# A gather of table rows in 4 KB pieces and six slots, in place of 8 KB pieces and three

## The chip, the core and the metric

The kernel runs on one core of a Trainium2 chip. The time is that of the device in microseconds (us), from three runs before the change. The core has a matrix engine (TensorE, PE in the rows), a vector engine (VectorE, DVE), a scalar engine (ScalarE, ACT), GpSimd (POOL) and a queue engine (SyncE, SP). Transfers that SP or GpSimd issue run on 16 DMA engines. Lines such as L607 are lines of the kernel.

## What is computed

```python
base = x @ W_base.T + b_base            # x: 2048 x 1024, W_base: 1024 x 1024
a = x @ A.T                             # A: 16 x 1024, so a has 16 values of r per sample
Bu = B_user[user_indices]               # B_user: 1250 x 1024 x 16
Bi = B_item[item_indices]               # B_item: 1250 x 1024 x 16
user_part = einsum('bor,br->bo', Bu, a)
item_part = einsum('bor,br->bo', Bi, a)
common_part = a @ W_common.T
return base + 2.0 * (user_part + item_part + common_part)
```

All is float32. Indices run from 1 to nearly 10,000 but the tables have 1250 rows, so an index past the end reads the last row. About seven samples in eight do that for each table. For these the last row stands in SBUF and TensorE multiplies it. The others need a table row of their own.

## The kernel before

**Base product.** The 2048 samples are 16 tiles of 128, two tiles a block: blocks u = 0 to 7. TensorE has each factor split in a high and a low part, so each tile takes 8 steps k of `x_hi*w_hi`, `x_hi*w_lo`, `x_lo*w_hi` (L869 to L871) into one of three PSUM tiles. A block's `x` comes in two DMA loads from SP (L232), which reuse four buffers: the load of block u waits until the tiles of block u - 4 are done, and on SP it stands behind the stores of `out` (L239). ScalarE makes `x_hi` (L391) from each half and VectorE makes `x_lo` (L524, `make_x_lo(u, h)`) from that. TensorE starts a block with `rank_a(u)` (L823, L824), 16 small matmuls that give `a` for the block. It waits there for both halves of `x_lo`.

**Rows of their own.** The samples that need a row are packed, by a rank worked out on the chip, into six sets of at most 128 entries, one entry per partition. Sets 0 to 3 take six tiles of one table each; sets 4 and 5 take two tiles of both tables. TensorE packs each set's row numbers and values of `a` into PSUM (`pack_entries`), VectorE writes them out as `fetch`, `to_row`/`entry_sample` and `a_entry` (`take_entries`, L549 to L568).

**Gathers.** The table is laid out so that a row has 16 values of r, each with 1024 floats (4 KB). GpSimd issues indirect DMAs (`gather`, L326). Each takes `RB` = 2 values of r for the 128 entries of a set, 8 KB a partition, into one of `SLOTS` = 3 slots of `rows`. A set has `CHUNKS` = 8 gathers. Entries that are absent skip the transfer. Gather n waits until VectorE has used slot n - 3 (`rows_used`). A set's first gather also waits for `fetch_ready`.

**Products.** VectorE's `row_products(s, chunks)` multiplies each value's 1024 floats by the entry's value of `a` and sums into `acc` (L606 for the first value of a set, L607 for the 15 others). There are three `acc` buffers, so sets 3, 4 and 5 reuse those of 0, 1 and 2. Sets 0 to 3 are added to the stored output in HBM by an accumulating indirect DMA from GpSimd (`add_to_out`, L340), each in its fixed place among the gathers. Sets 4 and 5 go through TensorE: ScalarE and VectorE split `acc` (`make_acc_hi` L434, `make_acc_lo` L626) and TensorE adds them to the last tiles through a selection matrix (`selected`, L934, L935). If a set had more than 128 entries, a further loop would run; it does not with these inputs.

**Order.** Each engine's order is written out by hand; engines run their own queue in order. On VectorE `make_x_lo`, `take_a`, `take_entries` and the products of the sets stand interleaved. `make_x_lo(6, 0)` stands behind the first two chunks of set 2, one more chunk follows, then `make_x_lo(6, 1)`; `make_x_lo(7, 0)` and `(7, 1)` stand in the same places of set 3. `make_x_lo(5, .)` stands around the second chunk of set 1.

Of the kernel before, what the change touches and what calls it, by code (L numbers as in the profile page):

```python
# [19 lines left out]
RING = 4  # L20
LOW_RING = 3
AFTER = 4
# [9 lines left out]
ACC_OF = (0, 1, 2, 0, 1, 2)  # L32
ACCS = 3

RB = 2
CHUNKS = R // RB
CHUNK = RB * OUT_F
SLOTS = 3
TABLE_CHUNKS = TABLES * ROWS * CHUNKS
ABSENT = float(1 << 19)  # L40
INFO = 2 + 2 * R
# [37 lines left out]
def rec_kernel(nc, idx, x_t, w_t, a_t, bias, common_t, table, out):  # L79
    f32, f32r, i32, bf16 = mybir.dt.float32, mybir.dt.float32r, mybir.dt.int32, mybir.dt.bfloat16  # L80
# [4 lines left out]
    with ctx:  # L85
        def sb(name, shape, dt=f32):
            return ctx.enter_context(nc.sbuf_tensor(name, shape, dt))

        def two(name, shape):


            size = 4
            for n in shape[1:]:
                size *= n
            at, _ = nc.bump_sbuf(size)
            return (nc.alloc_sbuf_tensor_at(name + "_raw", shape, f32, offset=at),
                    nc.alloc_sbuf_tensor_at(name, shape, f32r, offset=at))
# [4 lines left out]
        def sem(name):  # L102
            return ctx.enter_context(nc.semaphore(name))

        x_raw, x_lo = two("x_lo", [P, RING, KC, US])
# [6 lines left out]

        rows = sb("rows", [P, SLOTS, CHUNK])
        a_raw = sb("a_raw", [P, KC, R])
# [45 lines left out]
        over_set = sb("over_set", [P, SETS, SETC])  # L160
        over = sb("over", [P, COLS])
        over_chunk = sb("over_chunk", [P, COLS])
        over_fetch_all = x_raw[:, (AFTER + 1) % RING, 0, :].bitcast(i32).rearrange("p (c k) -> p c k", k=CHUNKS)
        over_fetch = sb("over_fetch", [P, TABLES, CHUNKS], i32)
        over_a = sb("over_a", [P, TABLES, R])

# [13 lines left out]
        last_loaded, left_loaded = sem("last_loaded"), sem("left_loaded")  # L180
        gathered = [sem(f"gathered{i}") for i in range(SLOTS)]
        stored = [sem(f"stored{i}") for i in range(2)]
# [107 lines left out]
        def _(pool):  # L290
# [29 lines left out]
            def gather(s, chunks):  # L320
                pool.wait_ge(fetch_ready, s + 1)
                for c in chunks:
                    n = s * CHUNKS + c
                    if n >= SLOTS:
                        pool.wait_ge(rows_used, n - SLOTS + 1)
                    pool.indirect_dma_start(  # L326
                        out=rows[:, n % SLOTS, :], out_offset=None, in_=table_chunks,
                        in_offset=bass.IndirectOffsetOnAxis(ap=fetch[:, s, c:c + 1], axis=0),
                        bounds_check=TABLE_CHUNKS - 1, oob_is_err=False).then_inc(gathered[n % SLOTS], 16)

            def add_to_out(s):

                pool.wait_ge(rows_used, (s + 1) * CHUNKS)
                pool.wait_ge(bank_b_taken, turn_b(f"rows{s}" if s < 2 else f"ent{s}") + 1)
                t = cols_of(s)[-1][0]
                pool.wait_ge(stored[t % 2], stored_by(t))
                pool.wait_ge(stored[(t - 1) % 2], stored_by(t - 1))
                if s >= 1:
                    pool.wait_ge(added, 16 * s)
                pool.indirect_dma_start(  # L340
                    out=out, out_offset=bass.IndirectOffsetOnAxis(ap=to_row[:, s:s + 1], axis=0),
                    in_=acc[:, ACC_OF[s], :], in_offset=None, compute_op=ALU.add).then_inc(added, 16)
# [1 line left out]
            pool.wait_ge(w_loaded[KC - 1], 16)  # L344
            gather(0, range(0, CHUNKS))
            gather(1, range(0, CHUNKS))
            gather(2, range(0, 5))
            add_to_out(0)
            gather(2, range(5, CHUNKS))
            add_to_out(1)  # L350
            gather(3, range(0, CHUNKS))
            gather(4, range(0, CHUNKS))
            gather(5, range(0, 1))
            add_to_out(2)
            gather(5, range(1, 4))
            add_to_out(3)
            gather(5, range(4, CHUNKS))

            pool.wait_ge(longest_ready, 1)
            pool.wait_ge(added, 16 * ADDED)  # L360
# [152 lines left out]
        def _(dve):  # L513
            steps = [0]

            def link(ins):

                steps[0] += 1
                ins.then_inc(dve_step, 1)
                dve.wait_ge(dve_step, steps[0])  # L520

            def make_x_lo(u, h):
                dve.wait_ge(x_hi_done, piece_no(u, h) + 1)
                dve.tensor_tensor(x_piece(x_lo, u, h), x_piece(x_raw, u, h), x_piece(x_hi, u, h).bitcast(f32),  # L524
                                  ALU.subtract).then_inc(x_lo_done, 1)
# [34 lines left out]
            def take_entries(s):  # L560
                dve.wait_ge(bank_b_filled, turn_b(f"ent{s}") + 1)
                if s >= 2:
                    take_rows(s)
                dve.tensor_reduce(a_entry[:, s, :], entry_ps[:, 2:INFO].rearrange("p (h r) -> p r h", h=2),
                                  axis=AX.X, op=ALU.add).then_inc(bank_b_taken, 1)
                dve.wait_ge(bank_b_taken, turn_b(f"ent{s}") + 1)
                if s >= ADDED:
                    dve.tensor_scalar(select[:, s - ADDED, :], count[:, :], entry_sample[:, s - ADDED:s - ADDED + 1], None,  # L568
                                      ALU.is_equal).then_inc(select_ready, 1)
# [33 lines left out]
            def multiply_rows(to, rows_r, a_r, start):  # L603

                if start:
                    return dve.tensor_scalar(to, rows_r, a_r, None, ALU.mult)  # L606
                return dve.scalar_tensor_tensor(to, rows_r, a_r, to, ALU.mult, ALU.add)  # L607

            def row_products(s, chunks):
                to = acc[:, ACC_OF[s], :]  # L610
                for c in chunks:
                    n = s * CHUNKS + c
                    if c == 0 and s >= ACCS:
                        dve.wait_ge(added, 16 * (s - ACCS + 1))
                    dve.wait_ge(gathered[n % SLOTS], 16 * (n // SLOTS + 1))
                    for j in range(RB):
                        r = c * RB + j
                        ins = multiply_rows(to, rows[:, n % SLOTS, j * OUT_F:(j + 1) * OUT_F], a_entry[:, s, r:r + 1], r == 0)
                        if j < RB - 1:
                            link(ins)  # L620
                    ins.then_inc(rows_used, 1)
                    dve.wait_ge(rows_used, n + 1)
# [73 lines left out]
            take_entries(0)  # L696
            make_x_lo(3, 0)
            make_x_lo(3, 1)
            row_products(0, range(0, 1))
            take_entries(1)  # L700
            row_products(0, range(1, 3))
            make_onehot(2)
            take_a(3)
            row_products(0, range(3, 4))
            make_x_lo(4, 0)
            row_products(0, range(4, 5))
            make_x_lo(4, 1)
            row_products(0, range(5, CHUNKS))
            take_a(4)
            row_products(1, range(0, 1))  # L710
            make_x_lo(5, 0)
            row_products(1, range(1, 2))
            make_x_lo(5, 1)
            row_products(1, range(2, 4))
            make_onehot(3)
            take_a(5)
            row_products(1, range(4, 7))
            take_entries(2)
            row_products(1, range(7, CHUNKS))
            take_entries(3)  # L720
            make_onehot(4)
            row_products(2, range(0, 2))
            make_x_lo(6, 0)
            row_products(2, range(2, 3))
            make_x_lo(6, 1)
            row_products(2, range(3, 5))
            take_a(6)
            row_products(2, range(5, CHUNKS))
            take_entries(4)
            make_onehot(5)  # L730
            row_products(3, range(0, 2))
            make_x_lo(7, 0)
            row_products(3, range(2, 3))
            make_x_lo(7, 1)
            row_products(3, range(3, 6))
            take_a(7)
            row_products(3, range(6, CHUNKS))
            row_products(4, range(0, 2))
            take_entries(5)
            row_products(4, range(2, CHUNKS))  # L740
            row_products(5, range(0, 1))
            make_acc_lo(4)
            row_products(5, range(1, CHUNKS))
            make_acc_lo(5)

            link(dve.tensor_reduce(longest[:, :], total[:, :], axis=AX.X, op=ALU.max))
# [2 lines left out]
            with dve.If(dve.value_load(longest_i[0:1, 0:1], min_val=0, max_val=SETC * P) > P):  # L749
# [14 lines left out]
                with dve.Fori(0, TILES) as t:  # L764
# [15 lines left out]
                    for n in range(TABLES * CHUNKS):  # L780
                        tab, c = divmod(n, CHUNKS)
                        dve.wait_ge(over_gathered[n % 2], t * (16 * TABLES * CHUNKS // 2) + 16 * (n // 2 + 1))
                        for j in range(RB):
                            r = c * RB + j
# [280 lines left out]
```

## Time and profile before

| | |
|---|---|
| time, median of 3 runs | 267.58 us (265.22 to 269.27) |
| the profiled execution's own time | 265.61 us |
| its span, first to last instruction | 264.0 us |
| mean granted clock of TensorE | 0.954 of full |
| PE busy | 225.5 us (85%), 1067 matmuls |
| DVE busy | 173.7 us (66%), 222 instructions |
| POOL busy | 71.5 us (27%), 76 instructions |
| ACT busy | 55.1 us (21%), 81 instructions |
| DMA | 56.35 MB in 14382 packets, mean 213 GB/s |

Busy time alone names no bound. What matters is what TensorE, the engine on which the work ends, waits for, and what holds up that. The engine columns of a view give busy time; a bracket behind a row gives the idle time of the engine just before it and what ended it. A granted clock of 1.00 is 2.4 GHz, 0.50 is 1.2 GHz.

### The profile page before, as it was taken

Reading aid. Unit: us, or ns where it says so; the run is one execution under the profiler, and the core shown is the slowest. Engines: PE = TensorE matmul, PEld = TensorE weight load, DVE = VectorE, ACT = ScalarE, POOL = GpSimd, SP = SyncE. Lnnn points to the kernel's source line nnn. Section 1 sums busy time; section 2 is a strip of 40 time slices with the busy share of each in tenths; the row PEclk is TensorE's granted clock in tenths of the full one; section 3 lists DMA queues with packets and bytes.
Section 4 is the critical chain, followed back from the end, with each engine's and each line's share of the span. In section 5 each row is a group of like instructions: output and inputs, shape, how many; then the busy total and the mean of one; then the engine's idle time right before and its main releaser. Section 6 shows DMA issues by size and latency. Waiting matters only on the chain.

```text
span 264.0 us, 2856 instructions
## 1 busy us (share of the span) xinstructions
PE 225.5 (85%) x1067; PEld 179.0 (68%) x1067; DVE 173.7 (66%) x222; ACT 55.1 (21%) x81; POOL 71.5 (27%) x76
## 2 busy tenths in 40 slices
PE   0999769999999909999469996499999999999960
PEld 0787546878777707788347784377887788788850
DVE  4891473296694878767977938889696829477200
ACT  4661261701420230113100203001010301100300
POOL 4001400024043224033536412243233436420000
PEclk9999999999999986999859999599999999999997
DMA  6999940537468554477798995766454575752030
GB/s 210 379 413 285 375 202 1 177 143 220 184 178 328 189 235 142 155 268 297 264 241 277 260 396 210 264 211 260 175 207 178 195 171 160 216 232 77 6 153 2
DMA packets 14382, 56.35 MB, mean 213 GB/s; under 512 B 4077, under 2 KB 4205, under 8 KB 10421
## 3 DMA queue, kind: packets, MB, share of 16 engines
q0 software_dynamic: 7488, 34.44, 40.2%
q1 hardware_dynamic: 6880, 21.73, 22.5%
q8 instruction: 8, 0.13, 0.2%
q14 instruction: 6, 0.05, 0.1%
HBM read 63.67 MB, written 10.49 MB: 281 GB/s over the span
## 4 chain that ended last, share of the span: by engine, by line
PE 65%; DMA 15%; DVE 12%; issue 2%; ACT 2%; SPq 0%; POOLq 0%; DVEq 0%
PE main_ps L869 15%; PE main_ps L870 14%; PE main_ps L871 14%; DMA rows<-table,fetch 13%; DVE acc_lo_raw L607 7%; PE ps_a L823 3%; PE main_ps L895 3%; PE ps_a L824 3%; PE main_ps L899 3%; PE main_ps L923 3%; PE main_ps L903 3%; DVE x_lo L524 2%; DMA w_lo_raw<-w_t 1%; PE main_ps L916 1%; PE ps_b L840 1%
## 5 line engine op out<-in xcount | busy, mean ns | idle before, releaser
L607 DVE SCALAR_TENSOR_TENSOR acc_lo_raw<-rows,a_entry,acc_lo_raw 128x1024 f32<-128x1024 f32 x90 | 115.6, 1284 | 25.9 <-DMA rows<-table,fetch 23.8
L326 POOL DMA_INDIRECT rows<-table,fetch x48 | 61.2, 1275 | 161.2 <-DVE acc_lo_raw L607 130.1
L869 PE MATMUL main_ps<-w_hi,x_hi 128*128 128x512 f32 x224 | 89.2, 398 | 0.0
L870 PE MATMUL main_ps<-w_lo,x_hi 128*128 128x512 f32 x224 | 87.6, 391 | 0.0
L871 PE MATMUL main_ps<-w_hi,x_lo 128*128 128x512 f32 x224 | 87.5, 391 | 0.0
L871 PEld LDWEIGHTS main_ps<-w_hi,x_lo 128*128 128x128 f32 x224 | 42.2, 188 | 9.2
L869 PEld LDWEIGHTS main_ps<-w_hi,x_hi 128*128 128x128 f32 x224 | 42.3, 189 | 8.6
L870 PEld LDWEIGHTS main_ps<-w_lo,x_hi 128*128 128x128 f32 x224 | 42.2, 189 | 8.1
L823 PE MATMUL ps_a<-x_hi,a_hl 128*32 128x256 f32 x64 | 19.1, 326 | 18.6 <-DVE x_lo L524 18.6
L424 ACT ACTIVATE out_sb<-main_ps 128x1024 f32<-128x1024 f32 x15 | 15.2, 1021 | 54.9 <-PE main_ps L871 33.3
L823 PEld LDWEIGHTS ps_a<-x_hi,a_hl 128*32 128x32 f32 x64 | 8.3, 129 | 22.1 <-DVE x_lo L524 19.7
L524 DVE TENSOR_TENSOR x_lo<-x_lo_raw,x_hi 128x1024 fp32r<-128x1024 f32 (+1 forms) x18 | 19.7, 1104 | 2.4 <-ACT x_hi L391 2.1
L391 ACT ACTIVATE x_hi<-x_lo_raw 128x1024 fp32r<-128x1024 f32 (+1 forms) x18 | 16.8, 956 | 16.9 <-DMA x_lo_raw<-x_t 16.9
L824 PE MATMUL ps_a<-x_lo,a_hl 128*16 128x256 f32 x64 | 18.9, 323 | 0.0
L529 DVE TENSOR_TENSOR w_lo<-w_lo_raw,w_hi 128x1024 fp32r<-128x1024 f32 x8 | 9.8, 1222 | 8.7 <-issue 5.6
L895 PE MATMUL main_ps<-w_hi,x_hi 128*128 128x512 f32 x32 | 9.9, 435 | 5.9 <-ACT w_hi L395 5.0
L401 ACT ACTIVATE at_sb<-ps_a 32x256 f32<-32x256 f32 x8 | 3.0, 374 | 55.3 <-PE ps_a L824 55.3
L575 DVE TENSOR_REDUCE a_all<-ps_b 128x32 f32<-128x64 f32 x8 | 1.8, 225 | 16.6 <-PE ps_b L832 16.5
L895 PEld LDWEIGHTS main_ps<-w_hi,x_hi 128*128 128x128 f32 x32 | 6.1, 205 | 7.5 <-issue 6.5
L606 DVE TENSOR_SCALAR acc_lo_raw<-rows,a_entry 128x1024 f32<-128x1024 f32 x6 | 4.5, 750 | 8.6 <-DMA out<-acc_lo_raw,to_row 6.3
L923 PE MATMUL main_ps<-last_w,low_t 128*128 128x512 f32 x32 | 9.6, 422 | 0.0
L899 PE MATMUL main_ps<-w_hi,x_lo 128*128 128x512 f32 x32 | 9.4, 420 | 0.0
(89 smaller groups left out, 135.9 us busy)
## 6 DMA issues: line engine op xcount, KB each, us to landing
out<-out_sb SPq DMA_DIRECT2D x15, 512.0 KB, 4.1
x_lo_raw<-x_t SPq DMA_DIRECT2D x14, 512.0 KB, 9.1
w_lo_raw<-w_t SPq DMA_DIRECT2D x8, 512.0 KB, 8.1
x_lo_raw<-x_t SPq DMA_DIRECT2D x4, 256.0 KB, 5.1
rows<-table,fetch POOLq DMA_INDIRECT x48, 7.0
out<-out_sb SPq DMA_DIRECT2D x2, 256.0 KB, 2.4
out_sb<-table SPq DMA_DIRECT2D x6, 64.0 KB
out_sb<-common_t SPq DMA_DIRECT2D x2, 64.0 KB
```

The source lines that it names most:

```text
L326: pool.indirect_dma_start(out=rows[:, n % SLOTS, :], out_offset=None, in_=table_chunks, in_offset=bass.IndirectOffsetOnAxis(ap=fetch[:, s, ...
L391: act.activation(x_piece(x_hi, u, h), x_piece(x_raw, u, h), ACT.Copy).then_inc(x_hi_done, 1)
L524: dve.tensor_tensor(x_piece(x_lo, u, h), x_piece(x_raw, u, h), x_piece(x_hi, u, h).bitcast(f32), ALU.subtract).then_inc(x_lo_done, 1)
L607: return dve.scalar_tensor_tensor(to, rows_r, a_r, to, ALU.mult, ALU.add)
L823: pe.matmul(at_ps, a_hl[:, k, :], x_hi[:, u % RING, k, :], start=(k == 0), stop=False)
L824: done = pe.matmul(at_ps[0:R, :], a_hl[:, k, 0:R], x_lo[:, u % RING, k, :], start=False, stop=(k == KC - 1))
L869: pe.matmul(to, x_hi[:, u % RING, k, x], w_hi[:, k, o], start=start, stop=False)
L870: pe.matmul(to, x_hi[:, u % RING, k, x], w_lo[:, k, o], start=False, stop=False)
L871: return pe.matmul(to, x_lo[:, u % RING, k, x], w_hi[:, k, o], start=False, stop=stop)
L895: pe.matmul(main(t, half), x_hi[:, 0, k, x[t]], w_hi[:, k, o[half]], start=(k == 0), stop=False)
L899: pe.matmul(main(t, half), x_lo[:, 0, k, x[t]], w_hi[:, k, o[half]], start=False, stop=False)
L923: done = pe.matmul(main(t, half), low_t[:, u % LOW_RING, j * P:(j + 1) * P], last_w[:, half * BANK:(half + 1) * BANK], start=False, stop=stop)
```

## The change

A gather takes one value of r (4 KB a partition) in place of two (8 KB). There are six slots in place of three, so `rows` keeps its size. A set now has 16 gathers, each waits for the product six values back, and a value's slot comes free after its own product. All places in the hand-written orders are doubled, so that each instruction stands behind the same value of r as before. `fetch` has 16 columns per set in place of 8, and the loop that does not run takes a larger scratch for it.

```diff
-RB = 2
+RB = 1
 CHUNKS = R // RB
 CHUNK = RB * OUT_F
-SLOTS = 3
+SLOTS = 6
...
-            gather(2, range(0, 5))
+            gather(2, range(0, 10))
             add_to_out(0)
-            gather(2, range(5, CHUNKS))
+            gather(2, range(10, CHUNKS))
             add_to_out(1)
             gather(3, range(0, CHUNKS))
             gather(4, range(0, CHUNKS))
-            gather(5, range(0, 1))
+            gather(5, range(0, 2))
             add_to_out(2)
-            gather(5, range(1, 4))
+            gather(5, range(2, 8))
             add_to_out(3)
-            gather(5, range(4, CHUNKS))
+            gather(5, range(8, CHUNKS))
...
-            row_products(2, range(0, 2))
+            row_products(2, range(0, 4))
             make_x_lo(6, 0)
-            row_products(2, range(2, 3))
+            row_products(2, range(4, 6))
             make_x_lo(6, 1)
...
-            row_products(3, range(0, 2))
+            row_products(3, range(0, 4))
             make_x_lo(7, 0)
-            row_products(3, range(2, 3))
+            row_products(3, range(4, 6))
             make_x_lo(7, 1)
```

On GpSimd the order is this, from the end of the constants to the last gather, with the rows of before marked - and those of the change marked +. `rows` are the slots, `table` and `fetch` the source and the row numbers, `out<-acc_lo_raw` an add to the output, and x21 means 21 in a row:

```order
 L318 MEMSET minus 17x1 x4
-L326 DMA rows<-table,fetch 128x2048 x21
+L326 DMA rows<-table,fetch 128x1024 x42
 L340 DMA out<-acc_lo_raw,to_row 2048x1024
-L326 DMA rows<-table,fetch 128x2048 x3
+L326 DMA rows<-table,fetch 128x1024 x6
 L340 DMA out<-acc_lo_raw,to_row 2048x1024
-L326 DMA rows<-table,fetch 128x2048 x17
+L326 DMA rows<-table,fetch 128x1024 x34
 L340 DMA out<-acc_lo_raw,to_row 2048x1024
```

Nothing moved past anything else: the adds stand behind the same values, and each gather of before became two.

On VectorE, from `take_entries(2)` to the products of set 2, the same kind of piece:

```order
 L607 SCALAR_TENSOR_TENSOR acc_lo_raw<-rows,a_entry,acc_lo_raw 128x1024 x6
-L549 TENSOR_SCALAR fetch<-chunk_no,ps_b 128x8
-L552 CAST to_row<-ps_b 128x1
-L564 TENSOR_REDUCE a_entry<-ps_b 128x16
-L607 SCALAR_TENSOR_TENSOR acc_lo_raw<-rows,a_entry,acc_lo_raw 128x1024 x2
-L549 TENSOR_SCALAR fetch<-chunk_no,ps_b 128x8
+L549 TENSOR_SCALAR fetch<-chunk_no,ps_b 128x16
+L552 CAST to_row<-ps_b 128x1
+L564 TENSOR_REDUCE a_entry<-ps_b 128x16
+L607 SCALAR_TENSOR_TENSOR acc_lo_raw<-rows,a_entry,acc_lo_raw 128x1024 x2
+L549 TENSOR_SCALAR fetch<-chunk_no,ps_b 128x16
```

The products and their places are the same; only the width of `fetch` differs. TensorE's order is the same in all its rows.

## Rows read from the trace of the kernel before

**Rows 1.** Costliest groups, whole kernel: line, engine, operation, count | busy, mean ns | idle before, releaser.

```profile
L607 DVE SCALAR_TENSOR_TENSOR acc_lo_raw<-rows,a_entry,acc_lo_raw 128x1024 f32<-128x1024 f32 x90 | 115.6, 1284 | 25.9 <-DMA rows<-table,fetch 23.8
L326 POOL DMA_INDIRECT rows<-table,fetch x48 | 61.2, 1275 | 161.2 <-DVE acc_lo_raw L607 130.1
```

**Rows 2.** Waits, whole kernel: who waited for whom: us in total, times, longest.

```profile
PE ps_a L823 <- DVE x_lo L524: 18.6, 3, 6.6
```

**Rows 3.** Timeline of TensorE: start us, duration, instruction, [idle before <- releaser].

```profile
98.77 0.42 PE L823 MATMUL ps_a<-x_hi,a_hl 128*32 128x256 f32 x1 [6.63 <-DVE x_lo L524]
...
134.31 0.42 PE L823 MATMUL ps_a<-x_hi,a_hl 128*32 128x256 f32 x1 [5.88 <-DVE x_lo L524]
...
168.50 0.42 PE L823 MATMUL ps_a<-x_hi,a_hl 128*32 128x256 f32 x1 [6.08 <-DVE x_lo L524]
```

**Rows 4.** Instructions of the tile rows: duration ns min/median/max, and landing times of its transfers.

```profile
L326 POOL DMA_INDIRECT rows<-table,fetch x48: 989/1334/1822, 25.6 to 235.6; - x48
...
DMA to landing us min/median/max: 5.6/7.0/10.4
```

**Rows 5.** Chain of waits that ended last, pieces in order: start us, duration, what.

```profile
111.85 8.49 DMA rows<-table,fetch
...
149.62 0.73 issue
150.34 10.37 DMA rows<-table,fetch
...
247.90 0.24 PE main_ps L934
...
255.26 0.60 ACT out_sb L429
```

**Rows 6.** Timeline of GpSimd, six instructions around the places spoken of.

```profile
117.87 0.99 POOL L326 DMA_INDIRECT rows<-table,fetch  x1 [4.62 <-DVE fetch L549]
119.16 0.99 POOL L326 DMA_INDIRECT rows<-table,fetch  x1 [0.30 <-issue]
...
131.65 1.62 POOL L340 DMA_INDIRECT out<-acc_lo_raw,to_row  x1 [0.30 <-issue]
133.87 1.32 POOL L326 DMA_INDIRECT rows<-table,fetch  x1 [0.60 <-issue]
...
209.35 2.17 POOL L340 DMA_INDIRECT out<-acc_lo_raw,to_row  x1 [2.42 <-issue]
...
235.64 1.40 POOL L326 DMA_INDIRECT rows<-table,fetch  x1 [6.12 <-DVE acc_lo_raw L607]
```

**Rows 7.** Timeline of VectorE, four places of sets 1 to 5.

```profile
116.82 0.23 DVE L549 TENSOR_SCALAR fetch<-chunk_no,ps_b 128x8 int32<-128x8 f32 x1 [0.47 <-PE ps_b L840]
...
149.72 2.61 DVE L607 SCALAR_TENSOR_TENSOR acc_lo_raw<-rows,a_entry,acc_lo_raw 128x1024 f32<-128x1024 f32 x2 [0.17 <-DMA rows<-table,fetch]
...
167.22 1.23 DVE L524 TENSOR_TENSOR x_lo<-x_lo_raw,x_hi 128x1024 fp32r<-128x1024 f32 x1
...
245.23 1.23 DVE L626 TENSOR_TENSOR acc_lo<-acc_lo_raw,x_hi 128x1024 fp32r<-128x1024 f32 x1 [1.20 <-ACT x_hi L434]
```

**Rows 8.** Timeline of ScalarE at blocks 5 and 7.

```profile
92.18 0.49 ACT L417 ACTIVATE low_t<-ps_a 128x384 fp32r<-128x384 f32 x1 [1.82 <-PE ps_a L857]
92.57 1.99 ACT L391 ACTIVATE x_hi<-x_lo_raw 128x1024 fp32r<-128x1024 f32 x2
...
161.66 1.06 ACT L391 ACTIVATE x_hi<-x_lo_raw 128x1024 fp32r<-128x1024 f32 x1 [2.65 <-DMA x_lo_raw<-x_t]
```

**Rows 9.** Two stretches: length, busy us of each engine (x instructions), TensorE clock, DMA share, GB/s.

```profile
116.00:120.00 4.00, 4.00 (x22) 3.42 (x21) 0.74 (x4) 0.00 (x0) 1.83 (x2) 1.00 0.95 341
135.00:169.00 34.00, 27.92 (x130) 21.86 (x129) 25.52 (x30) 5.33 (x8) 12.32 (x10) 0.90 0.84 276
```

**Rows 10.** DMA queues, whole kernel: GpSimd's queue: packets, MB, share of 16 engines.

```profile
q0 software_dynamic: 7488, 34.44, 40.2%
```

**Rows 11.** Timeline of SyncE's queue, the two loads of block 7.

```profile
147.83 1.22 SPq L232 DMA_DIRECT2D x_lo_raw<-x_t  x2
```

More of the change, by code:

```diff
@@ L162, in rec_kernel @@
         over_chunk = sb("over_chunk", [P, COLS])
-        over_fetch_all = x_raw[:, (AFTER + 1) % RING, 0, :].bitcast(i32).rearrange("p (c k) -> p c k", k=CHUNKS)
+        over_fetch_all = x_raw[:, (AFTER + 1) % RING, 0:2, :].rearrange("p k b -> p (k b)").bitcast(i32).rearrange("p (c k) -> p c k", k=CHUNKS)
         over_fetch = sb("over_fetch", [P, TABLES, CHUNKS], i32)
@@ L698, in _ @@
             make_x_lo(3, 1)
-            row_products(0, range(0, 1))
+            row_products(0, range(0, 2))
             take_entries(1)
-            row_products(0, range(1, 3))
+            row_products(0, range(2, 6))
             make_onehot(2)
             take_a(3)
-            row_products(0, range(3, 4))
+            row_products(0, range(6, 8))
             make_x_lo(4, 0)
-            row_products(0, range(4, 5))
+            row_products(0, range(8, 10))
             make_x_lo(4, 1)
-            row_products(0, range(5, CHUNKS))
+            row_products(0, range(10, CHUNKS))
@@ L709, in _ @@
             take_a(4)
-            row_products(1, range(0, 1))
+            row_products(1, range(0, 2))
             make_x_lo(5, 0)
-            row_products(1, range(1, 2))
+            row_products(1, range(2, 4))
             make_x_lo(5, 1)
-            row_products(1, range(2, 4))
+            row_products(1, range(4, 8))
             make_onehot(3)
             take_a(5)
-            row_products(1, range(4, 7))
+            row_products(1, range(8, 14))
             take_entries(2)
-            row_products(1, range(7, CHUNKS))
+            row_products(1, range(14, CHUNKS))
@@ L720, in _ @@
             take_entries(3)
             make_onehot(4)
-            row_products(2, range(0, 2))
+            row_products(2, range(0, 4))
             make_x_lo(6, 0)
-            row_products(2, range(2, 3))
+            row_products(2, range(4, 6))
             make_x_lo(6, 1)
-            row_products(2, range(3, 5))
+            row_products(2, range(6, 10))
             take_a(6)
-            row_products(2, range(5, CHUNKS))
+            row_products(2, range(10, CHUNKS))
             take_entries(4)
@@ L730, in _ @@
             make_onehot(5)
-            row_products(3, range(0, 2))
+            row_products(3, range(0, 4))
             make_x_lo(7, 0)
-            row_products(3, range(2, 3))
+            row_products(3, range(4, 6))
             make_x_lo(7, 1)
-            row_products(3, range(3, 6))
+            row_products(3, range(6, 12))
             take_a(7)
-            row_products(3, range(6, CHUNKS))
-            row_products(4, range(0, 2))
+            row_products(3, range(12, CHUNKS))
+            row_products(4, range(0, 4))
@@ L739, in _ @@
             take_entries(5)
-            row_products(4, range(2, CHUNKS))
-            row_products(5, range(0, 1))
+            row_products(4, range(4, CHUNKS))
+            row_products(5, range(0, 2))
             make_acc_lo(4)
-            row_products(5, range(1, CHUNKS))
+            row_products(5, range(2, CHUNKS))
             make_acc_lo(5)
```

## The prediction

> **What bounds the kernel now.** I read the costliest groups and the waits first. VectorE's 90 multiply-adds of table rows (L607) and GpSimd's 48 gathers (L326) lead, but TensorE is what ends the span: after the weights are in, it waits in three places only, 18.6 us together, each time for VectorE's `x_lo` (L524) [rows 1, 2]. The rows of TensorE's timeline give the three: 6.63 us for block 5, 5.88 for block 6, 6.08 for block 7 [rows 3]. From the last of them, at 168.50, the chain of waits stays on TensorE to 255.26, where the last evacuation starts [rows 3, 5]. So the end is that moment plus 86.8 us, as long as the selected sets arrive in time.
>
> Why is `x_lo` late? It stands in VectorE's queue between products. At block 5 it is not a gather: ScalarE waits for TensorE itself to fill `low_ps`, copies it at 92.18, and only then runs `x_hi`, from 92.57 to 94.56 [rows 8]; two products between the halves of `x_lo` do the rest. The change leaves this stall alone. Before blocks 6 and 7 the chain runs through gathers: from 111.85 one of 8.49 us, later one of 10.37 from 150.34, ahead of which stand 0.73 us from the product's end to the issue [rows 5]. `x_lo(7,1)` ends at 167.22 + 1.23 = 168.45 [rows 7]. What matters is how far this one moment moves. An earlier block 6 that isn't followed by an earlier block 7 only moves idle time.
>
> **What is computed is unchanged.** 96 products remain, in the same order against `x_lo`, at 1.285 us each [rows 1]; each already had a wait behind it. The `fetch` writes (L549) become 16 columns wide for 8. One takes 0.23 us at 8 [rows 7]; between nothing more and double, I take nothing more, since 128 times the columns (a product) take only some six times as long; twice the time would put 0.2 us on the sum, once. A slot of 4 KB times six takes the space of 8 KB times three. Bytes are unchanged, too: 34.44 MB on the gather queue, less 2.10 MB of the four adds, is 0.67 MB a gather [rows 10], and will be 0.34.
>
> **Removed: the grain.** Two things. A slot comes free one product earlier, 1.3 us; and a transfer is half as long. At 341 GB/s, which the engines moved from 116 to 120 us [rows 9], 0.67 MB take 2.0 us, so half saves 1.0. A latency of 10.4 us becomes 9.4, the shortest of 5.6 becomes 4.6 [rows 4]. Were the loop slot, issue, landing, product all that counts, six values would take 10.4 + 0.73 + 2.6 = 13.7 us now and 9.4 + 0.73 + 1.3 = 11.4 then; four such cycles stand between 111 and 168 us and 9.2 us would be won, before other bounds.
>
> The Trainium skill ("DMA: Bandwidth & Descriptors", section "Anatomy of one DMA — SWDGE (gpsimd) path") fits a DMA by 2.0 us plus bytes over 436 GB/s. By that the half gather is 0.8 us shorter where I take 1.0; the sum below would come out 0.2 us later. The trace has no 4 KB gather to decide it, and its shortest landing, 5.6 us, is well above what the fit makes of 0.67 MB.
>
> **Added: 48 issues on GpSimd.** One issue takes 1.275 us in the mean [rows 1], 0.989 to 1.822 [rows 4], and 0.30 lie between two when nothing holds the second [rows 6]. So a pitch p of 1.575 us; the bounds are 1.29 (117.87 to 119.16) and 2.12. I take the mean: the short issue at 119.16 has an almost idle VectorE beside it (0.74 of 4 us busy) [rows 6, 9], which won't hold through the stretch. The descriptors of one issue stay 128, so I see no reason for a cheaper one. A value cost half an issue, 0.79 us; now it costs 1.575, more than the 1.31 of its product. GpSimd, hidden until now, becomes the pacemaker.
>
> The stretch that decides: set 2's first gather waits for its row numbers, until 117.87 [rows 6]. Those come from TensorE's work behind the unchanged first stall, so this start stays. `x_lo(7,1)` stands behind the product of value 5 of set 3, the 22nd gather from there. Twenty-one pitches are 33.1 us. Two adds to the output stand between, each 2.2 us (131.65 to 133.87) [rows 6]. The issue starts at 117.87 + 33.1 + 4.4 = 155.4; with 9.4 us to landing, as after the two adds and beside the loads of block 7 [rows 5], it is there at 164.8; product 1.3 and `x_lo` 1.23 make 167.3. Against 168.45 that is **1.1 us earlier**. Its slot doesn't hold it: it needs the product of value 15 of set 2, which even now ends at 149.72 + 2.61 = 152.33 [rows 7], 0.73 later is 153.1. With no shorter landing (10.4) the gain is 0.1; with 4.6 it would hit the floor named next.
>
> The floor is ScalarE: block 7's second load makes `x_hi` wait to 161.66, and it ends at 162.72 [rows 8]. So `x_lo(7,1)` can't end before 163.95, 4.5 us ahead of now, unless that load lands sooner.
>
> Block 6 comes out alike: its last value before `x_lo(6,1)` is the sixth gather from 117.87, issued at 125.7, landed by 130.3 to 133.2 (4.6, or 7.5 for the 8.49 seen at 111.85 less 1.0), so `x_lo(6,1)` ends at 132.8 to 135.7; today TensorE goes on at 134.31 [rows 3].
>
> **The end.** Set 5 starts behind an add that starts at 209.35 [rows 6]: `acc` of set 2 must be out before set 5 writes it, and the add waits for a stored tile, so it moves with TensorE. TensorE uses it at 247.90, VectorE has it ready at 245.23 + 1.23 = 246.46: a cover of 1.4 us [rows 5, 7]. Behind the add, at 209.35 + 2.17 + 0.30 = 211.8, come 14 gathers and one add: the last issue is at 211.8 + 13p + 2.2 = 234.5, today's last at 235.64 [rows 6]. It lands 4.6 to 9.4 us later. Today's last products end at 245.23 - 1.20 = 244.03 and began 2.6 earlier, at 241.4: 5.8 us after their issue. With 5.8 the last product ends at 234.5 + 5.8 + 1.3 = 241.6. The cover holds.
>
> **Sum.** Own time of the profiled execution 265.61 - 1.15 = 264.5. That execution is 1.97 below the median of 267.58, so for the median **266.4 us**.
>
> **Rivals.**
>
> *Clear gain* (0.20). GpSimd's pitch falls to 1.29: its long issues vanish because VectorE waits more. Then 117.87 + 27.1 + 4.4 + 9.4 + 2.5 = 161.3, below the floor, so -4.5: 263.1. If block 7's load, issued at 147.83 and 12 to 14 us under way [rows 8, 11], comes 2 us sooner as well, -6.5: 261.1. For: one pair at 1.29. Against: most issues last 1.334 or more, and the engines' share from 135 to 169 is already 0.84 [rows 9], which leaves at most 5.4 us of that stretch.
>
> *GpSimd falls behind, slower* (0.18). By the same sum `x_lo(7,1)` ends at 134.2 + 21p. It breaks even at p = 1.63, is 5.3 us (2%) late at p = 1.88 and 10.3 late at 2.12: 272.9 and 277.9. Even the median issue, 1.334 + 0.30, makes no gain. The place is GpSimd's queue, from 117.87 on. For: issues of up to 1.822 us are there [rows 4]. Against: where GpSimd is late, VectorE waits for it, and the one such pair has a short issue. The Trainium skill ("SBUF — State Buffer", the box on the "DVE blocks DMA" trap in the section "SBUF: two separate sides") says that descriptor writing is shut out while certain VectorE operations run. By that the long issues stay long wherever VectorE works, and p goes toward its upper end, 272.9 and more. The 0.989 beside an idle VectorE agrees; what in the spread to 1.822 is such a lock, no row here tells.
>
> *Set 5 late* (0.12). Behind the second add the slot loop with 9.4 us rules, not the issue: value 8 is issued at 211.8 + 6 x 1.575 + 2.2 = 223.5, value 14 11.4 later, value 15 at 236.5, its product ends at 247.2. That is 3.2 past today, 1.7 past the cover: 1 to 3 us, if nothing was won before, 268.5 to 270.5. For: the gather behind an add is among the slowest now. Against: the two last values find the DMA engines quiet.
>
> *Forecast* (0.50): pitch 1.45 to 1.72, -3.8 to +1.9 us, in the median 263.8 to 269.5.
>
> **Numbers.** 2% is 5.3 us, about what a measurement of this kernel can tell from no change; the three runs of before spread by 4.05. Faster by more needs most of the clear gain with the load sooner, and a little for what I overlook: 0.12. Slower by more needs p above 1.88: 0.15. Within: 0.73. The range 261.5 to 272.0 leaves out the upper half of the slow rival and the end of the fast one.
>
> **What would show it.** Right: 96 gathers with a mean near 1.3 us and GpSimd's waits for VectorE (130.1 us now) below half; gathers from 118 to 155 us at 1.5 to 1.7; landings about 1 us shorter; TensorE's stalls still three, the last ending within 4 us of 168.5; VectorE's waits for gathers (23.8 us) not gone. Wrong: gathers of 1.9 us pitch, a stall of TensorE at its selected matmuls (L934), `x_lo(7,1)` before 164, or a first stall that moves.

## The result, and the profile after

The change made the kernel slower by a little: 269.71 us in the median of 15 runs against 267.50 for the kernel before in 15 runs beside it, a ratio of 1.0113 with a 95% interval of 1.0079 to 1.0147. That is 3.0 us, within the 2% and inside the range, but on the other side of no change than I forecast. The profiled execution took 271.27 us with a span of 269.6, 5.6 us longer than the one of before. Some executions of a kernel take over 1.5% longer than its fastest; the ratios leave these out.

The page of the changed kernel, its costliest groups (line, engine, operation, count | busy, mean ns | idle before, releaser) and its queue of gathers:

```profile
L326 POOL DMA_INDIRECT rows<-table,fetch x96 | 113.7, 1184 | 103.4 <-issue 29.1
L607 DVE SCALAR_TENSOR_TENSOR acc_lo_raw<-rows,a_entry,acc_lo_raw 128x1024 f32<-128x1024 f32 x90 | 115.5, 1284 | 20.3 <-DMA rows<-table,fetch 17.9
...
q0 software_dynamic: 14400, 34.45, 40.4%
```

Against [rows 1]: twice the issues at 1184 ns in place of 1275, GpSimd's idle time down from 161.2 to 103.4 us, VectorE's waits for gathers down from 23.8 to 17.9. The bytes are the same as in [rows 10], in nearly twice the packets. As seen from VectorE the gathers became no worse. So why is the end later?

TensorE's waits for `x_lo` in the changed kernel, from its timeline (start us, duration, instruction, [idle before <- releaser]):

```profile
99.16 0.42 PE L823 MATMUL ps_a<-x_hi,a_hl 128*32 128x256 f32 x1 [6.63 <-DVE x_lo L524]
...
136.14 0.42 PE L823 MATMUL ps_a<-x_hi,a_hl 128*32 128x256 f32 x1 [7.57 <-DVE x_lo L524]
...
168.96 0.42 PE L823 MATMUL ps_a<-x_hi,a_hl 128*32 128x256 f32 x1 [4.00 <-DVE x_lo L524]
```

And its last evacuation, from ScalarE's timeline:

```profile
257.00 0.60 ACT L429 ACTIVATE out_sb<-main_ps 128x512 f32<-128x512 f32 x1 [4.86 <-PE main_ps L935]
```

Set these beside [rows 3, 5]. The first stall is 6.63 us in both. The second is 1.69 longer and ends 1.83 later, the third is 2.08 shorter and ends 0.46 later. The last evacuation starts 1.74 later, of which 0.39 was there at the end of the first stall (99.16 against 98.77), before any gather of set 2. That leaves 3.9 of the 5.6 us, and they lie behind the last evacuation: 264.0 - 255.26 = 8.7 us of tail before, 269.6 - 257.00 = 12.6 after.

In the tail no engine is busy in the page's sense. What is there shows when one asks for the line that closes the program (L85), which each engine ends with. First the kernel before, then the changed one (engine queue, operation, count: duration ns min/median/max, start us):

```profile
L85 SPq DRAIN  x1: 7/7/7, 258.1 to 258.1; - x1
L85 POOLq DRAIN  x1: 4372/4372/4372, 259.4 to 259.4; - x1
L85 SPq EVENT_SEMAPHORE  x1: 17/17/17, 263.9 to 263.9; - x1
```

```profile
L85 SPq DRAIN  x1: 7/7/7, 259.9 to 259.9; - x1
L85 POOLq DRAIN  x1: 8295/8295/8295, 261.1 to 261.1; - x1
L85 SPq EVENT_SEMAPHORE  x1: 17/17/17, 269.6 to 269.6; - x1
```

GpSimd's closing DRAIN took 4.37 us with 52 DMAs issued by GpSimd (48 gathers, 4 adds) and 8.30 us with 100. It starts only after GpSimd's wait for the last stores of `out`, so all of it is on the end of the span. 3.92 us more there; everyone else has been done since 258 or 260.

**Where the 1.3 us between the third stall's end (+0.46) and the last evacuation (+1.74) come from.** The granted clock, in two stretches of the changed kernel (length, busy us of the engines, TensorE clock, DMA share, GB/s):

```profile
168.00:172.00 4.00, 3.04 (x15) 2.25 (x16) 3.93 (x4) 0.00 (x0) 2.61 (x3) 0.50 0.81 292
172.00:176.00 4.00, 4.00 (x14) 3.23 (x13) 3.89 (x4) 0.37 (x1) 3.08 (x4) 0.65 0.73 232
```

In the kernel before the same two stretches had 0.57 and 1.00: its clock had fallen to 1.2 GHz in the stall (0.58 from 164 to 168) and came back at about 171.5. After the change the clock was still full from 164 to 168 and low from 168 on, under work. At half clock work of TensorE takes twice as long: 0.5 x 3.04 + 0.35 x 4 = 2.9 us lost after the stall against 0.43 x 3.5 = 1.5 before. The difference is 1.4, close to the 1.3.

This tells two executions apart, not yet two kernels. The old grain does the same in an execution of before_early2 (its edit follows below): a third stall of only 3.52 us, and then

```profile
168.00:172.00 4.00, 2.28 (x12) 1.70 (x12) 3.93 (x4) 0.00 (x0) 1.33 (x1) 0.73 0.87 310
172.00:176.00 4.00, 4.00 (x18) 3.00 (x16) 2.75 (x3) 0.37 (x1) 1.78 (x2) 0.84 0.72 230
```

So neither the shorter third stall nor the low clock behind it is shown to be the change's doing.

### The profile page after: what moved, and what is told of

The parts are those of the page before. It is cut to its first block, busy times and chain, and to the rows that moved or that the text cites. A ratio compares the mean times of both kernels' runs of the same rounds, so it can differ in the third digit from the quotient of the medians.

```text
span 269.6 us, 3000 instructions
## 1 busy us (share of the span) xinstructions
PE 226.9 (84%) x1067; PEld 180.2 (67%) x1067; DVE 173.5 (64%) x222; ACT 55.1 (20%) x81; POOL 125.2 (46%) x124
## 3 DMA queue, kind: packets, MB, share of 16 engines
q0 software_dynamic: 14400, 34.45, 40.4%
## 4 chain that ended last, share of the span: by engine, by line
PE 70%; DVE 8%; DMA 8%; issue 5%; POOL 2%; ACT 2%; SPq 0%; POOLq 0%; DVEq 0%
PE main_ps L869 16%; PE main_ps L870 15%; PE main_ps L871 15%; DMA rows<-table,fetch 7%; DVE acc_lo_raw L607 4%; PE ps_a L823 3%; PE ps_a L824 3%; PE main_ps L895 3%; PE main_ps L923 3%; PE main_ps L899 3%; PE main_ps L903 2%; DVE x_lo L524 2%; POOL rows L326 2%; DMA w_lo_raw<-w_t 2%; PE ps_b L840 1%
## 5 line engine op out<-in xcount | busy, mean ns | idle before, releaser
L326 POOL DMA_INDIRECT rows<-table,fetch x96 | 113.7, 1184 | 103.4 <-issue 29.1
L607 DVE SCALAR_TENSOR_TENSOR acc_lo_raw<-rows,a_entry,acc_lo_raw 128x1024 f32<-128x1024 f32 x90 | 115.5, 1284 | 20.3 <-DMA rows<-table,fetch 17.9
L871 PE MATMUL main_ps<-w_hi,x_lo 128*128 128x512 f32 x224 | 87.9, 393 | 0.0
L869 PEld LDWEIGHTS main_ps<-w_hi,x_hi 128*128 128x128 f32 x224 | 42.9, 192 | 8.8
L895 PEld LDWEIGHTS main_ps<-w_hi,x_hi 128*128 128x128 f32 x32 | 6.1, 205 | 8.2 <-issue 7.2
L340 POOL DMA_INDIRECT out<-acc_lo_raw,to_row x4 | 8.2, 2056 | 7.1 <-DMA out<-out_sb 6.2
```

What stands on the lines that cost most here:

```text
L326: pool.indirect_dma_start(out=rows[:, n % SLOTS, :], out_offset=None, in_=table_chunks, in_offset=bass.IndirectOffsetOnAxis(ap=fetch[:, s, ...
L869: pe.matmul(to, x_hi[:, u % RING, k, x], w_hi[:, k, o], start=start, stop=False)
L871: return pe.matmul(to, x_lo[:, u % RING, k, x], w_hi[:, k, o], start=False, stop=stop)
L895: pe.matmul(main(t, half), x_hi[:, 0, k, x[t]], w_hi[:, k, o[half]], start=(k == 0), stop=False)
```

## Experiments

### The closing DRAIN: moved from the end, and priced

The edit of the first two kernels, on the kernel before and on the changed one, is the same. The waits for the last stores are needed only by the loop that doesn't run here, so they move into it:

```diff
             pool.wait_ge(longest_ready, 1)
             pool.wait_ge(added, 16 * ADDED)
-            for i in range(2):
-                pool.wait_ge(stored[i], stores[i])
             last_chunk = pool.to_reg(TABLE_CHUNKS - 1)
             with pool.If(pool.value_load(longest_i[0:1, 0:1], min_val=0, max_val=SETC * P) > P):
+                for i in range(2):
+                    pool.wait_ge(stored[i], stores[i])
```

> The kernel before, with GpSimd's two waits for the final stores moved into the branch that is not taken, so that GpSimd's closing DRAIN (L85) starts when the last gather and add are in, near 247 us, and not after the last store at 258. Theory A (the drain is a cost on the end of the span, about 84 ns for each of the 52 DMAs that GpSimd issued, 4.37 us in the trace): the drain runs under TensorE's last tiles, the span ends right after the last store, near 258.4 us against 264.0, ratio to before 0.979. Rival B (the drain waits for all the core's DMAs to be quiet, whatever GpSimd issued): it ends no sooner than before, ratio 1.00.

> The changed kernel with the same edit. Theory A: its drain of 8.30 us runs from about 249 to 257 us, under the last tiles, and is gone from the end; the ratio to before is 0.975 if the gathers themselves won the 1.15 us that I forecast, so 0.4% under the other kernel of this call with the same edit. Rival C (the gathers' pace loses time in the body, as the profiled execution with its 1.74 us later last evacuation suggests): 0.6% above the other kernel, ratio 0.985. Rival B: ratio 1.011 as the changed kernel itself.

The other two add 14 small DMAs from GpSimd to the kernel before, in the 21 us in which it waits for the weights; the first with 1 row for `rows`, the second with 128 (the lines that make the tensor and the semaphore are left out here):

```diff
+            for i in range(14):
+                pool.dma_start(probe[0:rows, 2 * i:2 * i + 2], table[0:rows, 2 * i:2 * i + 2]).then_inc(probed, 16)
+            pool.wait_ge(probed, 16 * 14)
             pool.wait_ge(w_loaded[KC - 1], 16)
```

> The kernel before with 14 more DMAs from GpSimd of one row of 8 bytes each, issued while it waits for the weights, and waited for there. They do no work for the result. Theory A by DMA: the drain grows from 4.37 to 4.37 + 14 x 0.083 = 5.5 us. Theory A by packet (7488 packets before, 14400 after, 0.58 ns each): 14 x 17 = 238 packets more, 4.5 us. Nothing else moves, since GpSimd is idle there for 21 us.

> The same with 14 DMAs of 128 rows of 8 bytes. By DMA: 5.5 us. By packet: 14 x 144 = 2016 packets more, 5.5 us too. So the two accounts differ only in the kernel with one row. Rival: the drain goes by bytes; then both stay at 4.4 us, but the changed kernel with equal bytes and twice the drain already speaks against it.

| kernel | DMAs of GpSimd | packets on its queue | DRAIN, us | ratio to before |
|---|---|---|---|---|
| before | 52 | 7488 | 4.372 | 1 |
| probe1 | 66 | 7936 | 5.516 | one run, 268.68 us |
| probe128 | 66 | 7936 | 5.516 | one run, 268.19 us |
| changed | 100 | 14400 | 8.295 | 1.0113 (1.0079 to 1.0147) |
| before_early | 52 | 7488 | 4.373 | 0.9787 (0.9735 to 0.9839) |
| after_early | 100 | 14400 | 8.295 | 0.9781 (0.9710 to 0.9852) |

GpSimd's closing line in probe1 and in probe128:

```profile
L85 POOLq DRAIN  x1: 5516/5516/5516, 261.3 to 261.3; - x1
...
L85 POOLq DRAIN  x1: 5516/5516/5516, 260.8 to 260.8; - x1
```

The closing lines of GpSimd and SyncE in after_early, and its last evacuation:

```profile
L85 POOLq DRAIN  x1: 8295/8295/8295, 247.0 to 247.0; - x1
L85 SPq DRAIN  x1: 7/7/7, 258.9 to 258.9; - x1
```

```profile
256.04 0.60 ACT L429 ACTIVATE out_sb<-main_ps 128x512 f32<-128x512 f32 x1 [4.86 <-PE main_ps L935]
```

The drain is as long as ever, but runs from 247.0 to 255.3, under TensorE's last tiles, and the span ends at 259.1, 3.1 us behind the last evacuation in place of 12.6. Theory A stands, B falls. (The ratio of after_early, 0.9781, lies between the 0.975 of my forecast for the body and the 0.985 of rival C, and its interval holds both.) The price: (5.516 - 4.372)/14 = 81.7 ns, (8.295 - 4.372)/48 = 81.7 ns. It is a price by DMA. The two probes have as many packets as each other, so that pair does not separate DMAs from packets as I had meant; but they added 448 packets and 1.14 us, and the change added 6912 packets and 3.92, 2.6 ns and 0.57 ns a packet. By packet the numbers don't agree, by DMA they agree to a tenth of a nanosecond.

The Trainium skill ("VectorE: DVE Perf Modes", section "The DRAIN you can't avoid") tells of DRAINs on all five engines that come from the code ahead of and behind the kernel and take a constant 12 ns or so. Whoever takes the closing DRAINs here for those is right by size for SyncE's 7 ns only. GpSimd's grow with its DMAs, and the measurement decides.

### Once more, for the sign of the grain

> before_early once more, beside after_early in one call, to settle the sign of what the grain does to the body once the drain is hidden. Ratio to before 0.979 as in its first call (5.6 us of 266).

> after_early once more. Theory A with my forecast for the body (-1.15 us): 0.4% below before_early2. Rival C (the body is slower by the 1.74 us of the first profiled execution): 0.6% above. From the ratio of the changed kernel (1.0113) less the drain's 3.92 us (1.5% of 267.5) the body should be 0.3% faster.

Ratios to before, timed side by side: 0.9764 (0.9720 to 0.9808) with slots of 8 KB, 0.9710 (0.9650 to 0.9770) with slots of 4 KB. After_early against before_early was 0.9994 the first time and 0.9945 here, in the mean 0.3% or 0.8 us faster. The changed kernel's +3.0 us less the drain's 3.92 gives -0.9. These point the way of the forecast of -1.15 for the body, though the intervals of the pairs also hold zero (about 0.8% each way). Rival C, 0.6% slower, as the 1.74 us of a single execution would have it, lies outside the second pair's interval but inside the first's. The two profiled executions of this pair have block 7's stall at 3.52 and 3.60 us and span 259.8 and 259.3.

The traces don't show the gain. From the end of the first stall to the last evacuation the old grain took 156.5 us in the kernel before (255.26 - 98.77) and 155.7 in before_early2; the new grain took 157.8, 157.6 and 155.7 in the changed kernel, after_early and after_early2. What the finer grain does to the body in this order of instructions is less than a microsecond or so, and its sign stays open.

### Do GpSimd's issues pace the gathers?

A memset ahead of each gather, waited for, on after_early and on before_early. GpSimd also waits once, ahead of its first gather, until the constants are made, as the memset writes one of them anew (not shown):

```diff
                     n = s * CHUNKS + c
+                    pool.memset(ones_f[:, :], 1.0).then_inc(paced, 1)
+                    pool.wait_ge(paced, n + 1)
```

> The changed kernel with GpSimd's final wait moved into the branch (after_early), and a memset of GpSimd ahead of each of its 96 gathers, waited for there: it lengthens the pitch of the gathers by some 0.3 to 0.4 us and moves no data that the result needs. Theory D (GpSimd's issues pace values 0 to 5 of set 2 and the 22 gathers to value 5 of set 3): block 6 starts 5 x 0.35 = 1.8 us later, the gather of value 5 of set 3 is issued 7 us later, near 162, and block 7 starts 4 to 5 us later; so 1.5% to 2% above after_early. Rival E (landing time and slots pace them, the issues are hidden): within 0.5% of after_early.

> before_early with the memset and its wait ahead of each of the 48 gathers: it made the pitch of back-to-back gathers 2.0 us in place of 1.3 in after_slow and cost 40 us there. Theory D (only where a value costs a whole issue is GpSimd the pacemaker): here the memset runs while GpSimd would wait for a slot, and with two values to an issue a pitch of 2.0 is still under the 2.6 of their products, so less than 1% above before_early. Rival (GpSimd's work disturbs VectorE or the transfers whatever the grain): several per cent.

First GpSimd's timeline in after_slow, gathers that follow on each other; then two of TensorE's waits there, at block 7 and at the selected matmuls:

```profile
113.00 1.00 POOL L329 DMA_INDIRECT rows<-table,fetch  x1 [0.79 <-DVE acc_lo_raw L612]
114.00 0.22 POOL L325 MEMSET ones_f<- 128x128 f32 x1
115.01 1.00 POOL L329 DMA_INDIRECT rows<-table,fetch  x1 [0.79 <-DVE acc_lo_raw L612]
```

```profile
183.29 0.42 PE L828 MATMUL ps_a<-x_hi,a_hl 128*32 128x256 f32 x1 [8.79 <-DVE x_lo L529]
...
252.35 0.77 PE L939 MATMUL main_ps<-x_hi,select 128*128 128x512 f32 x1 [13.82 <-DVE acc_lo L631]
```

The edit was heavier than I had said: the pitch went from 1.3 to 2.01 us, so 0.7 more a gather. after_slow came out at 1.1328 (1.1226 to 1.1431) of before, 41 us above after_early, most of the 96 x 0.72 = 69 us. Block 7 starts at 183.29 in place of 168.96, and from then on VectorE's sets are late even for the selected matmuls. before_slow was 0.9801 (0.9724 to 0.9878, two runs), 0.4% above before_early: there the memset runs while GpSimd waits for a slot. So with one value to an issue GpSimd is the pacemaker at a pitch of 2.0, and with two it isn't. At the pitch that the change has, about 1.48 (1184 ns and 0.30), the question is open from this pair; the next kernel speaks to it.

> after_early with five slots of one value in place of six: the same 96 issues, one value less in flight. Theory D (issues pace): the slots are not what holds a gather between 118 and 155 us, so less than 0.4% slower than after_early. Rival E (slot loop: landing 5 to 9 us, 0.73 to the issue, 1.3 of product, shared by 5 values in place of 6): a value takes 1.6 to 2.2 us in place of 1.3 to 1.8, 22 values put block 7 6 us later, 2% slower.

`SLOTS = 5` in after_early: 1.0107 (1.0057 to 1.0157) of before, 3.3% to 4.1% above the two timings of after_early, 8.7 us or more. I had 0.4% by theory D, 2% by E; the loss is larger than both. GpSimd's timeline at set 2 shows what holds it:

```profile
123.71 0.99 POOL L326 DMA_INDIRECT rows<-table,fetch  x1 [0.30 <-issue]
126.28 1.23 POOL L326 DMA_INDIRECT rows<-table,fetch  x1 [1.58 <-DVE acc_lo_raw L607]
```

GpSimd waits 1.58 us for a slot, where six slots had it issue ten gathers in a row with 0.30 between. So theory D in its plain form falls: one slot less costs more than the issues could hide. Whether six are enough is not shown, as seven were not tried. Where all of them arise isn't shown either: the profiled execution spans 264.6 us, 5.5 more than that of after_early, and 2.1 of these stand already at block 5.

### Is it the grain at all that sets the end?

The stalls come from where `x_lo` stands. Four kernels move it: first for blocks 6 and 7, then for block 5 too (there also ScalarE's `x_hi`), each with the old and the new grain, all with GpSimd's final wait moved. The edit of the last, with the new grain:

```diff
+            make_x_hi(5, 0)
+            make_x_hi(5, 1)
             spread_a(4)
             evacuate(4)
             copy_low(4)
-            make_x_hi(5, 0)
-            make_x_hi(5, 1)
...
-            row_products(1, range(0, 2))
             make_x_lo(5, 0)
-            row_products(1, range(2, 4))
             make_x_lo(5, 1)
+            row_products(1, range(0, 2))
+            row_products(1, range(2, 4))
...
-            row_products(2, range(0, 4))
             make_x_lo(6, 0)
-            row_products(2, range(4, 6))
             make_x_lo(6, 1)
-            row_products(2, range(6, 10))
+            row_products(2, range(0, 10))
...
-            row_products(3, range(0, 4))
+            row_products(3, range(0, 2))
             make_x_lo(7, 0)
-            row_products(3, range(4, 6))
             make_x_lo(7, 1)
-            row_products(3, range(6, 12))
+            row_products(3, range(2, 12))
```

> The kernel before with GpSimd's final wait moved (before_early), and on VectorE both halves of x_lo of block 6 ahead of all products of set 2, those of block 7 behind one chunk of set 3. Theory F (the end is set by when x_lo of blocks 6 and 7 stand in VectorE's queue, whatever the gathers' grain): the stall of 5.9 to 6.2 us at block 6 is gone, since x_hi is there at 122.7 and TensorE comes at 128.4; the load of block 7 starts that much sooner; the span ends 7 to 8 us before that of before_early, ratio to before near 0.95, and VectorE's last products become the bound. Rival G: the products pushed back make set 2 and 3 late and the stall returns at the selected matmuls (L934), gain below 3 us.

> The same two moves in the changed kernel (after_early with x_lo first). Theory F: the same gain, ratio to before 0.95. If VectorE's products are then the bound and the finer grain speeds them, it is 0.5% to 1% faster than xlo_first; if GpSimd's issues hold them, 0.5% to 1% slower.

> xlo_first1 (six slots of one value, GpSimd's final wait moved, x_lo of blocks 6 and 7 ahead of products) with block 5 treated alike: on ScalarE x_hi of block 5 ahead of spread_a(4), on VectorE both halves of x_lo ahead of set 1's first products. Theory F: the stall of 6.63 us at block 5 is gone too, another 4 to 6 us, ratio to before 0.945. Rival H: VectorE's chain of products, which the moves do not shorten, is the bound by now, and the gain comes back as waits at block 7 or at the selected matmuls; ratio 0.96 to 0.965.

> The three moves of x_lo (blocks 5, 6, 7) and of GpSimd's final wait with the old grain: three slots of two values. If the finer grain is worth something where VectorE's products are the bound, this is slower than the kernel with six slots of one value: a slot comes free 1.3 us later and a transfer is about 1 us longer in each of the loops that hold VectorE, so 1% to 2% above it, ratio to before 0.95 to 0.96. If the issues eat that, the two are within 0.5%, ratio 0.938 to 0.943.

> The kernel with the three moves and six slots of one value once more, so that both grains are timed in one call. Ratio to before 0.9385 as before.

| | slots of 8 KB | slots of 4 KB |
|---|---|---|
| final wait moved | 0.9787, 0.9764 | 0.9781, 0.9710 |
| + blocks 6, 7 | 0.9696 (0.9604 to 0.9789) | 0.9634 (0.9543 to 0.9726) |
| + block 5 | 0.9566 (0.9513 to 0.9619) | 0.9385 (0.9347 to 0.9422), 0.9407 (0.9353 to 0.9462) |

With blocks 6 and 7 alone the gain was a third of what theory F gave, and the two grains' intervals overlap. Block 6's stall is gone, as forecast, but block 7's became 8.23 us (9.07 in xlo_all). In xlo_first (an execution of 261.75 us, where the others took 256.51 to 258.98), ScalarE's timeline and then VectorE's:

```profile
157.84 1.06 ACT L391 ACTIVATE x_hi<-x_lo_raw 128x1024 fp32r<-128x1024 f32 x1 [11.31 <-DMA x_lo_raw<-x_t]
161.97 1.06 ACT L391 ACTIVATE x_hi<-x_lo_raw 128x1024 fp32r<-128x1024 f32 x1 [3.07 <-DMA x_lo_raw<-x_t]
```

```profile
161.12 0.75 DVE L606 TENSOR_SCALAR acc_lo_raw<-rows,a_entry 128x1024 f32<-128x1024 f32 x1 [4.27 <-DMA rows<-table,fetch]
```

TensorE came sooner, the load of block 7 didn't: its second half is in use at 161.97, at 161.66 in [rows 8], though issued at 145.57 for 147.83 [rows 11]. The first gather of set 3, ahead of `x_lo` in the queue, is no sooner either. `x_hi` ends at 163.03 and the products ahead of `x_lo` at 163.19: the floor of the prediction and the gathers stop the gain at the same place. In xlo_all, an execution of usual length (254.81 us), it is so again, 158.40 and 158.64.

With block 5 moved as well the loads of block 7 are issued at 136.25, and it is the fastest kernel of the study: 250.56 and 251.53 us in the median, 6% under the kernel before. TensorE's waits in xlo_all1 from 85 us on, and GpSimd's closing DRAIN:

```profile
92.48 0.28 PE L820 MATMUL ps_a<-x_hi,a_hl 128*32 128x256 f32 x1 [0.67 <-ACT low_t L417]
...
120.54 0.30 PE L820 MATMUL ps_a<-x_hi,a_hl 128*32 128x256 f32 x1 [0.45 <-DVE x_lo L524]
...
156.40 0.42 PE L820 MATMUL ps_a<-x_hi,a_hl 128*32 128x256 f32 x1 [9.15 <-DVE x_lo L524]
```

```profile
L85 POOLq DRAIN  x1: 8295/8295/8295, 237.6 to 237.6; - x1
```

Two of the three stalls are down to 0.5 to 0.7 us; block 7's is 9.15. The load doesn't hold it any more, `x_hi` ends at 148.31; `x_lo` starts at 153.95, behind the first products of set 3, which waited 0.90 and 0.50 us for gathers. That is the wait that rival H named, VectorE's chain, though the ratio came out better than both F and H had it. Here the grain shows: timed side by side, the old grain is at 0.9566 and the new at 0.9407, with a gap of 0.005 between the intervals, a difference of 1.6% of the time before or 4.2 us. Of the 9.2 us that the prediction had for a loop with no other bound that is less than half. How much of it is the freer slot and how much the shorter transfer no kernel here separates.

## Why the prediction was wrong

**The step that failed** is the sum's frame: "So the end is that moment plus 86.8 us", with everything behind the last evacuation carried over as it was. 8.7 us lay there and I took them for fixed. Half of it was a drain that costs 81.7 ns for each DMA that GpSimd had issued, and the change adds 48. Measured, this term is +3.92 us; the sum had 0. With it the same sum would have given 266.4 + 3.9 = 270.3 us, and 269.71 was measured.

That 269.71 lies inside the range is luck of the signs and not a mechanism foreseen: no rival had the tail in it. And the other term, -1.15 us for the body, is not confirmed by this agreement; the timings leave it at -0.8 to -0.9 with zero inside the intervals, the traces show no gain.

**Right by the numbers.** Set 2's first gather starts at 118.01 (forecast 117.87). The gather of value 5 of set 3:

```profile
154.93 0.99 POOL L326 DMA_INDIRECT rows<-table,fetch  x1 [0.30 <-issue]
```

It was forecast for 155.4. Inside, two errors cancel in part: the pitch was 1.49 in place of 1.575 (36.92 us from the first issue to this, less 5.61 for the two adds, over 21), the adds kept GpSimd longer, 2.64 and 2.35 us of issue in place of 1.62. The shortest landings were shorter: the gather issued at 119.87 released its product at 124.84, 5.0 us, that at 123.43 at 128.65, 5.2, where [rows 4] had 5.6 as the shortest. The 1.0 us taken off, and the 0.8 of the Trainium skill's fit ("DMA: Bandwidth & Descriptors", section "Anatomy of one DMA — SWDGE (gpsimd) path"), can't be told apart by these rows. The long ones don't show it: value 5 of set 2, issued at 126.02, was used at 133.54, 7.5 us, and value 2 of set 3, issued at 151.03, at 161.18, 10.2 us where I had 9.4. The first stall kept its 6.63 us. Set 5's cover held: no wait at L934.

**Not as forecast.** `x_lo(6,1)` ended at 136.09, 0.4 past the latest that I had. `x_lo(7,1)` ended at 168.90, not 167.3. From VectorE's timeline:

```profile
156.79 0.24 DVE L549 TENSOR_SCALAR fetch<-chunk_no,ps_b 128x16 int32<-128x16 f32 x1 [4.32 <-issue]
...
161.18 2.69 DVE L607 SCALAR_TENSOR_TENSOR acc_lo_raw<-rows,a_entry,acc_lo_raw 128x1024 f32<-128x1024 f32 x2 [1.01 <-DMA rows<-table,fetch]
...
167.68 1.22 DVE L524 TENSOR_TENSOR x_lo<-x_lo_raw,x_hi 128x1024 fp32r<-128x1024 f32 x1
```

The gather of value 5 was in time, so the sum's path, GpSimd's queue to that value, wasn't the one that ended last. What was late stands ahead of it. `take_entries(4)` came at 156.79 in place of 154.25, right behind TensorE's `ps_b` at 156.16 (L840), since block 6's stall had ended 1.83 us later and the low clock then took more (0.50 from 136 to 140, where the kernel before had 0.84); and value 2 held VectorE for 1.01 us. The prediction had treated block 6 as of no account for block 7. And the clock: 1.4 us more than before were lost under work behind the third stall in this execution. No rival priced either.

One reason given for the pitch also fell. I took short issues for something that goes with an idle VectorE, and the slow rival had them long wherever VectorE works. Here VectorE's products run without a gap from 144.59 to 152.47, and the gathers issued at 149.73 and 151.03 took 1.00 and 0.99 us. The one at 161.33, under products too, took 1.99. What makes an issue long stays open.

**The rivals.** The clear gain didn't come, though GpSimd's median issue fell to 1014 ns: the long ones kept the pitch at 1.49, and VectorE was held ahead of the gather as told above. The floor was no lower, with the second half of block 7's load in use at 161.93. GpSimd behind: not at its pitch of 1.49; after_slow shows what it costs at 2.0, where the formula 134.2 + 21p gives 176 for `x_lo(7,1)` and 183.2 was seen, and the lateness of the sets behind it, which the formula leaves out, cost nearly twice that delay on top. GpSimd's waits for VectorE fell to 49.5 us, below half of 130.1, as forecast. "GpSimd becomes the pacemaker" is not shown: its issues stand back to back from 118.01 to 154.93, but the slots matter too, as after5 shows, and what VectorE waited for longest ahead of `x_lo(7,1)` was TensorE's `ps_b`. Set 5 late: no.

## What to carry to other kernels

Read what lies behind the last busy instruction before taking it as fixed: ask for the closing line of each engine, and see which starts last and what its length goes with. If GpSimd issues many DMAs, let it reach its end early; don't have it wait for another queue's last store unless it must. And where an engine's order holds another up (here `x_lo` behind products), move that first; only then can a finer transfer show what it is worth, 1.6% here, where with the old order its gain couldn't be told from nothing.

## What the runs showed of the hardware that I had not expected

GpSimd's closing DRAIN takes 81.7 ns for each DMA that it issued, whatever its rows or bytes: 4.372 us at 52, 5.516 at 66, 8.295 at 100 DMAs, a line with 0.12 us at none, and the same to 1 ns in kernels with the same count but for one: before_slow, with 52 DMAs and its memsets, had 4.311. (That DMAs of 1 row and of 128 gave the same 5.516 us, and that 48 more gathers with equal bytes in all cost as much each as 14 DMAs of almost none, is what "whatever" rests on.) And a shorter stall of TensorE can give back less than its length: in the profiled execution of the change the third stall was 2.1 us shorter, but the 1.2 GHz stretch fell on the work behind it and took back 1.4.
